# Bilinear sampling of a deformable convolution: clipped steps along x on column differences in place of five hats on values

### What does this kernel compute?

```python
offsets = _conv2d(x, off_w, off_b)             # 8 heads x 9 taps x (dx, dy)
aw = jax.nn.sigmoid(_conv2d(x, attn_w, attn_b))
v = jnp.einsum('oc,nchw->nohw', Wv, x)
...
xp = (gx + 1.0) * 0.5 * (W - 1)                # place of the sample, from gx and gy
yp = (gy + 1.0) * 0.5 * (H - 1)
...
sampled = corner(y0, x0, wy0 * wx0) + corner(y0, x1, wy0 * wx1) + corner(y1, x0, wy1 * wx0) + corner(y1, x1, wy1 * wx1)
head_out = jnp.einsum('nhckxy,nhkxy->nhcxy', sampled, awr)
return jnp.einsum('oc,nchw->nohw', Wo, combined)
```

### What does the change do?

The hats in x go. Each row of values is read through a base (the column two to the left, or one for the outermost rows) and clipped steps between 0 and 1 on the differences of neighbouring columns: 16 step cells and 5 base cells. The step cells go through TensorE; the base cells are the products of y hats and modulation themselves, summed over taps on DVE by a tree of four additions. POOL makes the differences; values and differences (vd) are moved together, the first five columns as one piece and the rest as another. The front is also rearranged: casts of weights go to ACT, the split of the weights is in two parts, ranges and images are dealt out otherwise, the values are made in two halves, and 26 filler matmuls stand where 16 stood.

```diff
 PADX = W - 1
 VW = W + 2 * PADX
 FULL = 2 * (W - 1) + 1
-DX = [1, 2, 2, 2, 1]
-ROWS = (2, 1, 3, 0, 4)
-CELL0 = {2: 0, 1: 5, 3: 10, 0: 15, 4: 18}
+DYS = (0, -1, 1, -2, 2)
+STEPS_X = ((-2, 4), (-2, 4), (-2, 4), (-1, 2), (-1, 2))
+BASES = (-2, -2, -2, -1, -1)
+STEP0 = (0, 4, 8, 12, 14)
+BASE0 = 16
 CELLS = 21
-GROUPS = ((0, 8, 2), (8, 15, 3), (15, 18, 4))
-OWN_ROW = 4
-APPLY = (4, 2, 1, 3, 0)
-RANGES = ((0, 5), (5, 9), (9, PW))
-DVE_IMAGES = (N, N // 2, N // 2)
+GROUPS = ((0, 8, 2), (8, 16, 5))
+APPLY = ((0,), (1,), (2,), (3, 4))
+TERMS = (4, 4, 4, 4, 5)
+VCOLS = W + 3
+PIECES = (0, 5, VCOLS)
+RANGES = ((0, 5), (5, 10), (10, PW))
+DVE_IMAGES = (N, N // 2, N)
+LOW_TAPS = (0, 5, K2)
 BEFORE = (0, 1, 2, 0, 0)
 BETWEEN = (3, 2, 2, 0, 0)
-WARM_LOAD, WARM_START, WARM_CHUNK = 11, 16, (0, 0, 0, 16, 10)
+WARM_LOAD, WARM_START, WARM_CHUNK = 11, 26, (0, 0, 0, 16, 10)
 WARM_IN = (5, 4, 0)
 PARTS = 3
 
...
+        def base_sums(c, engine, queue):
+
+            cx = CHUNKS[c][1] * HEADS
+            taps = prod[:, 0:K2 * CELLS * cx].rearrange("p (k s) -> p k s", k=K2)[:, :, BASE0 * cx:CELLS * cx]
+            done = 4 * c
+            engine.tensor_tensor(taps[:, 0:4], taps[:, 0:4], taps[:, 4:8], ALU.add).then_inc(base_steps, 1)
+            queue.wait_ge(base_steps, done + 1)
+            engine.tensor_tensor(taps[:, 0:2], taps[:, 0:2], taps[:, 2:4], ALU.add).then_inc(base_steps, 1)
+            queue.wait_ge(base_steps, done + 2)
+            engine.tensor_tensor(taps[:, 0], taps[:, 0], taps[:, 1], ALU.add).then_inc(base_steps, 1)
+            queue.wait_ge(base_steps, done + 3)
+            engine.tensor_tensor(cell[:, :, 0:cx], taps[:, 0].rearrange("p (q s) -> p q s", s=cx),
+                                 taps[:, 8].rearrange("p (q s) -> p q s", s=cx), ALU.add).then_inc(base_steps, 1)
 
...
-            sp.wait_ge(v_ready, 1)
-            for i in (4, 1, 3, 0):
-                d = (i - WIN) * N
-                dst, src = (slice(0, P - d), slice(d, P)) if d > 0 else (slice(-d, P), slice(0, P + d))
-                sp.dma_start(v[dst, i, WIN:WIN + W, :], v[src, WIN, WIN:WIN + W, :]).then_inc(v_moved[i], 16)
+            def row_parts(i):
+                d = DYS[i] * N
+                return (slice(0, P - d), slice(d, P)) if d > 0 else (slice(-d, P), slice(0, P + d))
+
+            sp.wait_ge(v_zero, 2)
+            sp.wait_ge(dv_zero, 1)
+            for k, copied in enumerate((1, 4)):
+                sp.wait_ge(v_ready, copied)
+                sp.wait_ge(dv_ready, k + 1)
+                for i in range(1, ND):
+                    dst, src = row_parts(i)
+                    at = BASES[i] - BASES[0]
+                    xa, xb = max(PIECES[k], at), PIECES[k + 1]
+                    sp.dma_start(vd[dst, i, :, xa - at:xb - at, :], vd[src, 0, :, xa:xb, :]).then_inc(moved[k][i], 16)
...
+                nc.gpsimd.memset(keep[:, :], 1.0).then_inc(keep_ready, 1)
+                pool.wait_ge(keep_ready, 1)
+                nc.gpsimd.memset(keep[:, :].rearrange("p (r i) -> p r i", i=W)[:, :, W - 1:W], 0.0)
...
+            pool.wait_ge(g_low, len(RANGES))
             nc.gpsimd.memset(wp_s[:, :, :, :], 0.0).then_inc(wp_zero, 1)
...
+            pool.wait_ge(v_zero, 2)
+            for k, copied in enumerate((1, 4)):
+                xa, xb = PIECES[k], min(PIECES[k + 1], VCOLS - 1)
+                pool.wait_ge(v_ready, copied)
+                nc.gpsimd.tensor_tensor(dv[:, 0, xa:xb, :], v[:, 0, xa + 1:xb + 1, :], v[:, 0, xa:xb, :],
+                                        ALU.subtract).then_inc(dv_ready, 1)
+            borders_and_mask()
...
+            nc.scalar.activation(dv[:, 1:ND].rearrange("p d x c -> p d (x c)"),
+                                 ones[:, :].unsqueeze(1).to_broadcast([P, ND - 1, VCOLS * C]), ACT.Copy,
+                                 scale=0.0).then_inc(dv_zero, 1)
+
+            act.wait_ge(ld_w0[2], 32)
+            nc.scalar.activation(bias_r[:, :], bias_s[:, :], ACT.Copy).then_inc(bias_high, 1)
             act.wait_ge(ld_w0[1], 16)
             act.wait_ge(zeroed, 2)
-            nc.scalar.activation(w_pair[hi, 0::2, :], w_raw[:, 1::KS, :], ACT.Copy).then_inc(w_high, 1)
+            nc.scalar.activation(w_pair[hi, 0::2, :], w_raw[:, 1::KS, :], ACT.Copy).then_inc(w_pair_ready, 1)
+            nc.scalar.activation(w_pair[lo, :, :].rearrange("p (y s) q -> p y s q", s=2),
+                                 w_raw.rearrange("p (y x) q -> p y x q", x=KS)[:, :, 0::2, :],
+                                 ACT.Copy).then_inc(w_pair_ready, 1)
             nc.scalar.activation(w_cross[lo, :, :], w_raw, ACT.Copy).then_inc(w_high, 1)
 
...
             def copy_high(r):
-                act.wait_ge(g_high, r + 1)
+                act.wait_ge(g_normed, r + 1)
+                from_act = sum(N - n for n in DVE_IMAGES[0:r + 1])
+                if from_act:
+                    act.wait_ge(g_ready, from_act)
                 xa, xb = RANGES[r]
                 xl = max(xa, 1)
-                nc.scalar.activation(g_pair[hi, xl - 1:xb - 1], g_pair[lo, xl:xb], ACT.Copy)
-                nc.scalar.activation(g_cross[hi, xa:xb], g_pair[lo, xa:xb], ACT.Copy).then_inc(g_copied, 1)
-
+                nc.scalar.activation(g_pair[hi, xl - 1:xb - 1], g_t[:, xl:xb], ACT.Copy).then_inc(g_shifted, 1)
+                nc.scalar.activation(g_cross[hi, xa:xb], g_t[:, xa:xb], ACT.Copy).then_inc(g_copied, 1)
+
+            copy_high(0)
             normalised(1)
-            copy_high(0)
-            act.wait_ge(ld_w0[2], 32)
-            nc.scalar.activation(bias_r[:, :], bias_s[:, :], ACT.Copy).then_inc(w_high, 1)
-            normalised(2)
             copy_high(1)
 
-            def copy_values():
-                act.wait_ge(v_zero, 1)
...
+            def copy_values(half):
+                act.wait_ge(v_zero, 2)
+                act.wait_ge(v_ps, half + 1)
+                for b in range(2 * half, 2 * half + 2):
+                    nc.scalar.activation(v[:, 0, 2 + 4 * b:2 + 4 * (b + 1), :],
+                                         bank[4 + b][:, :].rearrange("p (x q) -> p x q", q=P)[:, :, 0:C],
+                                         ACT.Copy).then_inc(v_ready, 1)
...
+            def sizes_and_modulation(c):
+                x0, w = CHUNKS[c]
                 xs = slice(x0, x0 + w)
                 act.wait_ge(u_ready, c + 1)
...
+                                     u[:, 0:2 * K2, xs, :], ACT.Abs, scale=STEP).then_inc(dist_done, 1)
+                if c >= 2:
+                    act.wait_ge(prod_ready, ND * (c - 1))
+
+            def row_distances(c):
+
+                for i in range(1, ND):
+                    nc.scalar.activation(functions(c, 1, i), displacement(c, 1), ACT.Abs, bias=-float(DYS[i]),
+                                         scale=STEP).then_inc(dist_done, 1)
+
+            def short_of(c):
+
+                for i in range(1, ND):
+                    nc.scalar.activation(functions(c, 0, i), displacement(c, 0), ACT.Relu, bias=float(i - 2),
+                                         scale=-STEP).then_inc(dist_done, 1)
...
+            def row_hats(c):
+                _, ck = sizes(c)
+                act.wait_ge(dist_done, (2 * ND - 1) * c + ND)
+                nc.scalar.activation(hat[:, c % 2, 0, 0:2 * ck], dist[:, 0:2 * ck], ACT.Relu, bias=1.0, scale=-1.0)
+                nc.scalar.activation(hat[:, c % 2, 1:ND, ck:2 * ck], hat[:, c % 2, 1:ND, ck:2 * ck], ACT.Relu,
+                                     bias=1.0, scale=-1.0).then_inc(hat_ready, 1)
+
+            def steps_x(c):
+                _, ck = sizes(c)
+                act.wait_ge(dist_done, (2 * ND - 1) * (c + 1))
+                nc.scalar.activation(hat[:, c % 2, 1:ND, 0:ck], hat[:, c % 2, 1:ND, 0:ck], ACT.Relu,
+                                     bias=1.0, scale=-1.0).then_inc(hat_ready, 1)
+                nc.scalar.activation(dist[:, 0:2 * ck], dist[:, 0:2 * ck], ACT.Relu, bias=-float(WIN),
                                      accum_out=vfar_sum[:, c:c + 1]).then_inc(far_test, 1)
-                act.wait_ge(far_test, c + 1)
-                nc.scalar.activation(hat[:, c % 2, :, 0:2 * ck], hat[:, c % 2, :, 0:2 * ck], ACT.Relu, bias=1.0,
-                                     scale=-1.0).then_inc(hat_ready, 1)
...
+            copy_offsets(0)
+            sizes_and_modulation(0)
+            row_distances(0)
             copy_high(2)
-            copy_offsets(0)
-            distances(0, 0, ND)
-            hats(0)
-            copy_values()
+            row_hats(0)
+            copy_values(0)
+            short_of(0)
+            steps_x(0)
+            copy_values(1)
             copy_offsets(1)
-            distances(1, 0, 1)
+            sizes_and_modulation(1)
             for c in range(NC):
                 if c:
                     evacuate(c - 1)
                     if c + 1 < NC:
-                        distances(c + 1, 0, 1)
-                for g in range(len(GROUPS)):
-                    copy_sums(c, g)
```

(217 more changed lines are left out.)

83 lines of the change are left out of this document (32 added, 51 removed).

### What did one profiled run look like?

How to read it: one execution, slowest core, us unless ns; L and a number is a source line. 1 busy time by engine, 2 the same in 40 slices (tenths; PEclk the granted TensorE clock), 3 DMA queues, 4 the chain that set the end, 5 groups by cost and what they waited for, 6 DMA issues and landing times.

```text
span 148.9 us, 3277 instructions
## 1 busy us (share of the span) xinstructions
PE 130.4 (88%) x1390; PEld 111.0 (75%) x1390; DVE 111.5 (75%) x207; ACT 59.2 (40%) x108; POOL 18.6 (13%) x27
## 2 busy tenths in 40 slices
PE   4991899998997999999999998899779999797790
PEld 3771899996997989999899986787445567465460
DVE  5579991493489997999979999998574297965701
ACT  3069569639904494036942046001120317021100
POOL 8940600000000000000054000000011001030100
PEclk9999659999999999999999999999995999999999
DMA  2920000049843000000000000000000000000033
GB/s 87 232 31 0 0 0 4 0 141 256 186 108 72 2 4 0 0 0 4 0 0 0 4 0 0 0 0 4 2 0 4 0 4 4 0 4 0 0 75 70
DMA packets 6624, 4.85 MB, mean 33 GB/s; under 512 B 4672, under 2 KB 5954, under 8 KB 6610
## 3 DMA queue, kind: packets, MB, share of 16 engines
q1 hardware_dynamic: 6002, 4.12, 11.3%
q10 hardware_dynamic: 608, 0.52, 1.4%
HBM read 2.22 MB, written 0.52 MB: 18 GB/s over the span
## 4 chain that ended last, share of the span: by engine, by line
PE 51%; DVE 24%; issue 9%; ACT 5%; DMA 4%; POOL 2%; SPq 1%; POOLq 1%; DVEq 0%
PE bank L979 11%; PE bank L998 9%; PE bank L1023 7%; DVE prod L739 7%; PE bank L971 6%; DMA prod<-in_w_off 4%; PE bank L1120 4%; DVE part L766 3%; DVE x_t L858 3%; PE bank L1153 3%; PE bank L948 2%; DVE wy L774 2%; DVE pooled L864 2%; DVE bn L586 2%; PE bank L932 2%
## 5 line engine op out<-in xcount | busy, mean ns | idle before, releaser
L739 DVE TENSOR_TENSOR prod<-hat,wy 128x1440 f32<-128x1440 f32 (+3 forms) x25 | 27.3, 1158 | 0.0
L766 DVE TENSOR_TENSOR part<-v,bank 128x1280 f32<-128x1280 f32 (+3 forms) x20 | 21.7, 1109 | 7.0 <-PE bank L1023 3.5
L998 PE MATMUL bank<-cst,prod 128*128 128x128 f32 (+3 forms) x189 | 22.3, 272 | 0.8 <-DVE prod L739 0.8
L1023 PE MATMUL bank<-cst,part 128*128 128x128 f32 x168 | 21.1, 274 | 1.8 <-DVE part L766 1.4
L998 PEld LDWEIGHTS bank<-cst,prod 128*128 128x128 f32 (+3 forms) x189 | 20.7, 131 | 1.4 <-DVE prod L739 1.0
L979 PE MATMUL bank<-w_cross,g_cross 128*128 128x216 f32 x144 | 21.0, 296 | 0.5 <-POOL bias_r L385 0.5
L1023 PEld LDWEIGHTS bank<-cst,part 128*128 128x128 f32 x168 | 18.3, 140 | 3.2 <-DVE part L766 3.0
L979 PEld LDWEIGHTS bank<-w_cross,g_cross 128*128 128x128 f32 x144 | 19.6, 213 | 0.6 <-issue 0.6
L932 PE MATMUL bank<-ones_r 128*128 128x512 f32 x62 | 17.5, 433 | 2.1 <-POOL w_pair L370 2.1
L971 PE MATMUL bank<-w_pair,g_pair 128*128 128x216 f32 x96 | 14.6, 292 | 3.4 <-ACT g_cross L432 3.4
L932 PEld LDWEIGHTS bank<-ones_r 128*128 128x128 f32 x62 | 12.4, 209 | 4.7 <-POOL w_pair L370 2.1
(11 more groups left out here) (94 smaller groups left out, 159.3 us busy)
## 6 DMA issues: line engine op xcount, KB each, us to landing
v<-v SPq DMA_DIRECT2D x2, 480.0 KB, 6.1
v<-v SPq DMA_DIRECT2D x2, 448.0 KB, 5.8
prod<-in_w_off SPq DMA_DIRECT2D x1, 486.0 KB, 5.7
w_s<-in_w SPq DMA_DIRECT2D x4, 72.0 KB, 4.1
wc_s<-in_wc SPq DMA_DIRECT2D x2, 144.0 KB, 2.9
wp_s<-in_wp SPq DMA_DIRECT2D x4, 72.0 KB, 2.4
x_b<-in_x SPq DMA_DIRECT2D x2, 128.0 KB, 3.3
x_b<-in_x ACTq DMA_DIRECT2D x2, 128.0 KB, 3.3
```

Of the source, the lines that this page charges most:

```text
L739: return nc.vector.tensor_tensor(prod[:, 0:K2 * CELLS * cx].rearrange("p (k q s) -> p q k s", k=K2, s=cx)[:, q0:q0 + nd], hat[:, c % 2, d0 ...
L766: nc.vector.tensor_tensor(part[:, n % PARTS, 0:nd, 0:cv].rearrange("p d (q e) -> p d q e", e=HD), moved, weights.unsqueeze(3).to_broadcast ...
L998: last = nc.tensor.matmul(out_ps[0:size, b * P:(b + 1) * P], prod[:, at:at + size], ident, start=(b == 0 and t == 0), stop=(b == n - 1 and ...
L1023: last = nc.tensor.matmul(comb_bank[:, j * P:(j + 1) * P], part[:, n % PARTS, d, j * P:(j + 1) * P], ident, start=(m == 0 and d == 0 and j ...
```

### How fast was the old version?

| what | before |
|---|---|
| median of 3 runs (lowest to highest) | 149.56 us (149.03 to 150.86) |
| the profiled execution, its span | 150.8 us, 148.9 us |
| busy: PE, DVE, ACT, POOL | 130.4, 111.5, 59.2, 18.6 us |
| span to the last addition of L0, and L1 after it | 107.3 us, 41.6 us |
| DMA of moved rows, issue to landing | 6.1 and 5.8 us, 480 and 448 KB each |

### Faster or slower?

New time over old: 0.9648, so faster.

The changed kernel takes 144.56 us (143.15 to 145.19, 4 runs) against 149.33 us (149.03 to 150.86, 4 runs): the ratio is 0.9648, with a 95% interval of 0.9542 to 0.9753. That is faster by 4.8 us, 2.1 us short of the gain that leads to 142.5 us. The profiled execution took 145.17 us, with a span of 143.4 us.

The account below looks back on a forecast made before the run. The prediction took the middle of the kernel as bound by DVE and TensorE together. From 149.56 us it took 4.0 for the later chunks and 3.0 for the front, giving 142.5 us, between 139.5 and 146.0.

Parts of the forecast that it names:

- The products and the transposes: Middle chunks: DVE's products shrink from 21 cells to 16, about 1.6 us in four columns; nine of 45 TensorE transposes go, 1.0 us.
- The tree of four additions: DVE, base cells: 1.4 us at the products' rate, with four starts about the 1.70 of the reduction replaced; nothing won.
- A chunk gains the smaller of what the two engines lose.: Middle of the kernel, bound by DVE and TensorE together: counted as 1.2 us each for the second and third chunk.
- The fourth and fifth chunk: Later chunks: 1.3 us gained in the fourth and 0.6 in the fifth, less 0.3 for base terms.
- the term of 0.3: Later chunks: 0.3 us taken off the gain because five base terms now come last.
- The front: Before the first chunk: ten more fillers keep TensorE's clock up, cross taps and values wait for less; about 3 us sooner.
- The first chunk's earlier start: First chunk: begins about 3 us sooner, and 3.0 us were taken off the kernel's time for it.
- The moves: Moves of values and differences: grow from 1.9 to about 4.6 MB, 22 us at 212 GB/s, but should stay hidden.

### Why was the prediction right, and where it missed?

The direction and the range were right (144.56 us in 139.5 to 146.0); the gain came to 4.8 us where the time forecast meant about 7.

The main cause of the gain is the shorter work on DVE: products over 16 cells instead of 21, 5.23 us instead of 6.73 in a chunk of four columns. With four cells' worth of products put back on DVE and all else as changed, the kernel takes 148.1 us instead of 144.56, and the attention part ends 4.77 us later, more than the 3.09 us by which the second to fifth chunk had become shorter. The fourth and fifth chunk show it best: they gained 1.24 and 0.80 us, and the products put back take 1.57 and 0.82 us away again. In the second and third the products put back also hold up TensorE's second sum over taps, so that there they cost more than had been gained. The second cause is TensorE's: with nine transposes put back in each chunk the kernel takes 145.9 us and that part ends 2.47 us later. The two overlap, as a chunk's path passes through both engines, and so they do not add up to the gain.

With no clock lost the change is worth 4.1 us: an execution of the kernel before with ten more filler matmuls ahead of its first convolution, and one of the changed kernel with ten fewer, both at a granted clock of 1.00, took 147.42 and 143.28 us (the kernel before as it stands took 147.44 in its one execution at 1.00). About 1.0 us of it lies ahead of the second chunk and 3.1 us in the second to fifth. The rest of the 4.8 us, about 0.6 us by this estimate, is clock, of which the kernel before lost more.

- **The products and the transposes.** The forecast took about 1.6 us off DVE and 1.0 off TensorE in a chunk of four columns. DVE's products became 1.50 us shorter, and TensorE's busy time in the third chunk 0.96 us; the nine transposes, put back, took 1.15 us as a row of their own. The tree of four additions that sums the base cells was held equal to the reduction of 1.70 us that it replaces, and takes about 2.0.
- **"A chunk gains the smaller of what the two engines lose."** This step failed. The second and third chunk were to gain 1.2 us each (by the rule itself it would have been the 1.0 of TensorE) and gained 0.53 and 0.52. In the third TensorE's idle time grew from 0.17 to 0.62 us. The sum over taps now comes in two groups instead of three, and TensorE stands still for 0.47 us after the second one until ScalarE has copied it; before, the third group's sum filled that time. With one convolution column moved into that gap, 0.37 and 0.35 us of it came back. The saved instructions had been covering a wait.
- **The fourth and fifth chunk** were to gain 1.3 and 0.3 us net and gained 1.24 and 0.80. In the fourth nothing but DVE counts: nine transposes more cost it 0.01 us, products of four cells 1.57. In the fifth both count (0.89 and 0.82), and the term of 0.3, a gain of 0.6 less 0.3 for the base terms that come last, was too small.
- **The front.** The first chunk was to begin about 3 us sooner, above all because fillers keep TensorE's clock. It begins 3.62 us sooner, but hardly for that reason, so that this hit is in good part luck. With 26 fillers alone the kernel before keeps a clock of 1.00 where it had 0.61, and its first chunk begins only 0.17 us sooner, as DVE waits for ScalarE's hats. With the rearranged front alone, in which ScalarE copies the first offsets ahead of the last range, it begins 1.87 us sooner. The remaining 1.75 us no run isolates; in the changed kernel DVE begins as soon as the hats in y are there, where it had waited for those in x too. The clock counts at the second chunk: kept by 26 fillers, it brings that chunk of the kernel before forward by 1.94 us, of the 2.66 us that the whole change brings. It was also wrong that the change needs the fillers for it: with 16 it idles 2.66 us, keeps its clock and takes 144.0 us. In the medians ten fillers take the kernel before from 148.98 to 147.62 us, 1.36 us and not 1.94, as the profiled execution, at 150.8 us, was longer than the median one.
- **The first chunk's earlier start** was counted in full, and part of it was lost: the first chunk grows from 13.99 to 14.95 us. TensorE waits 0.81 us for the copy of the second half of the values, which the change makes last; with both halves ahead of the last two columns the chunk takes 14.39 us and the kernel takes 143.0.
- **The moves** stayed hidden, as forecast. They carry 4.3 MB where 4.6 were forecast. DMA is busy for 0.90 of the second chunk, at 169 GB/s, and neither DVE nor TensorE waits for it there.
- **What is left of the difference** lies in the clock. In the profiles the attention part ends 5.75 us sooner, more than the 4.8 us between the medians. Behind it both profiled executions lost clock alike (41.58 us before and 41.83 after, both at 0.96; at 1.00 the changed kernel with 16 fillers needs 40.17). But the one of the kernel before, at a mean clock of 0.966, took 150.8 us, above its median of 149.33, and the changed one, at 0.988, took 145.17, above its 144.56 by less. So the median gains less than 5.75 us.

### What carries over to other kernels?

When work is cut from two engines that hand results to each other, look at what the cut instructions were covering: taking out a group of sums that filled the time of a copy brings its own length only if other work takes its place. Before counting on fillers, compare a stretch at a lost clock with one at a kept clock in the same kernel; here ten of them were worth 1.36 us before the change and nothing after it. An engine that starts earlier brings only what the next one in the chain can take up: of 3.62 us at the first chunk, 2.66 arrived at the second.

### What did the runs show of the hardware?

DVE was held up by POOL. In the changed kernel POOL's subtraction of the columns coincides with a small addition on DVE; first the timeline of POOL, then that of DVE:

```profile
30.19 2.02 POOL L439 TENSOR_TENSOR vd<-vd 128x832 f32<-128x832 f32 x1 [4.05 <-ACT vd L499]
```

```profile
30.07 0.33 DVE L325 TENSOR_TENSOR prod<-prod 128x160 f32<-128x160 f32 x1
30.43 1.88 DVE L327 TENSOR_TENSOR prod<-prod 128x80 f32<-128x80 f32 x1
32.35 0.24 DVE L329 TENSOR_TENSOR cell<-prod 128x80 f32<-128x80 f32 x1
```

The addition of 80 elements takes 1.88 us where the next one of the same size takes 0.24: it ends 0.1 us after POOL does (32.31 and 32.21). POOL's first subtraction (from 24.88, 1.26 us) overlaps in the same way with an instruction of DVE that reads two tiles (from 25.32): it takes 0.98 us, and 0.30 in the kernel before. With the values made first the subtraction ran during the five products of the first chunk, which then took 4.62 us in place of 2.83. The Trainium skill, in "SBUF — State Buffer", section "Who interferes with whom", says that a DVE instruction with two inputs in SBUF contends with a GpSimd instruction that reads SBUF, that the ports they share are an exclusive lock, and that the order of issue decides which of the two waits. The traces agree: the addition ahead of it (30.07), begun before POOL, kept its 0.33 us. The rest of the first chunk is set by TensorE and ScalarE, so this stall did not show in the time as a whole; it would where DVE is the last to end.

The length of the last wait did not decide by itself whether TensorE lost its clock in these runs. After 3.43 us without work the kernel before ran at 0.61 of the full clock from 14.50 to 21.00 us, and at 0.50 of it, the level of 1.2 GHz, from 16.50 to 22.20 us. After 2.66 us the changed kernel with 16 fillers ran at 1.00, the level of 2.4 GHz, in the same window. The kernel before with the rearranged front alone ran at 1.00 for another 1.5 us after a wait of 1.86 us, and then at 0.57 from 26.00 to 34.00 us. What decides it stays open here.
